# Scan layer of a four-layer network: six of 32 du*B products through ScalarE and TensorE instead of four, other step orders, loops unrolled by four chunks

**Trace summary.** The page is one execution under the profiler, slowest core; times in us unless marked ns, Lnnn a source line. Parts: engine busy times, 40 slices in busy tenths (PEclk is TensorE's granted clock), DMA queues, the critical chain, the costliest instruction groups (busy, mean ns, idle before and its releaser), DMA issues. The chain is left out here.

```text
span 9136.9 us, 154193 instructions
## 1 busy us (share of the span) xinstructions
PE 8111.4 (89%) x42338; PEld 5678.4 (62%) x42338; DVE 7277.9 (80%) x8330; ACT 6100.1 (67%) x10979; POOL 6586.2 (72%) x3188
## 2 busy tenths in 40 slices
PE   9999999887888888888888888888888888888889
PEld 2775577554666566666666666666666666666678
DVE  7003400227999999999999999999999999999986
ACT  1222122337878888788888888878888888888763
POOL 0000000007999999999999999999999999999962
PEclk9999999998999999999999999999999999999999
DMA  0000000343444434434444443443444444444352
GB/s 27 10 18 28 5 14 11 116 132 96 125 123 123 122 122 127 122 123 123 123 128 123 122 124 121 127 123 121 124 125 125 122 122 121 125 126 123 122 172 80
DMA packets 592368, 951.81 MB, mean 104 GB/s; under 512 B 58371, under 2 KB 243687, under 8 KB 582359
## 3 DMA queue, kind: packets, MB, share of 16 engines
q1 hardware_dynamic: 582359, 875.27, 30.2%
q0 software_dynamic: 9216, 67.11, 3.8%
HBM read 778.58 MB, written 96.47 MB: 96 GB/s over the span
## 5 line engine op out<-in xcount | busy, mean ns | idle before, releaser
L1468 POOL TENSOR_TENSOR mm_hc<-mm_h,mm_c 128x1024 f32<-128x1024 f32 x2048 | 4831.7, 2382 | 276.3 <-DVE mm_h L1416 259.7
L1416 DVE TENSOR_TENSOR_SCAN mm_h<-mm_da,mm_carry,mm_p_q 128x512 f32<-128x512 f32 x3072 | 3750.6, 1270 | 0.0
L1118 PEld LDWEIGHTS mm_p_y<-mm_ident,mm_hc 128*128 128x128 f32 x16384 | 1979.2, 145 | 458.3 <-issue 343.3
L1118 PE MATMUL mm_p_y<-mm_ident,mm_hc 128*128 128x128 f32 x16384 | 2210.9, 280 | 3.9 <-POOL mm_hc L1468 3.9
L1282 ACT ACTIVATE mm_da<-mm_dt,mm_a 128x512 f32<-128x512 f32 x3072 | 2045.1, 716 | 12.6 <-DMA mm_dt<-mm_sp_e 7.1
L1394 DVE TENSOR_TENSOR mm_p_q<-mm_du,mm_p_q 128x512 f32<-128x512 f32 x2560 | 1634.1, 687 | 166.3 <-POOL mm_du L1452 100.2
L1406 DVE TENSOR_TENSOR_SCAN mm_h<-mm_p_q,mm_carry,mm_bu 128x512 f32<-128x512 f32 x1024 | 1250.6, 1267 | 0.0
L1459 POOL TENSOR_TENSOR mm_bu<-mm_du,mm_b 128x1024 f32<-128x1024 f32 x512 | 1210.6, 2364 | 11.7 <-DMA mm_b<-bc 9.6
L1078 PE MATMUL mm_p_w<-mm_hs,mm_taps 128*128 128x512 f32 x2048 | 1015.2, 620 | 107.9 <-ACT mm_du_t L1213 105.4
L234 PE MATMUL at_p_all<-at_v,at_probs 128*128 128x257 f32 x4096 | 931.3, 381 | 11.9 <-DVEq L305 11.9
L354 POOL COPY at_qnow<-at_qa 128x512 bf16 x16 | 9.7, 609 | 1256.1 <-PE at_p_all L220 658.6
(11 more groups left out here) (255 smaller groups left out, 10892.9 us busy)
## 6 DMA issues: line engine op xcount, KB each, us to landing
mm_c<-bc SPq DMA_DIRECT2D x2048, 256.0 KB, 3.3
mm_b<-bc SPq DMA_DIRECT2D x512, 256.0 KB, 3.5
mm_dt<-mm_sp_e POOLq DMA_DIRECT2D x64, 1024.0 KB, 8.6
mm_xn<-xn SPq DMA_DIRECT2D x65, 512.0 KB, 5.1
xn<-fc_xn SPq DMA_DIRECT2D x256, 128.0 KB, 2.1
mix<-mm_out SPq DMA_DIRECT2D x128, 256.0 KB, 3.5
co_xo<-mix SPq DMA_DIRECT2D x128, 256.0 KB, 2.9
at_xT<-in_xT SPq DMA_DIRECT2D x4, 2048.0 KB, 10.5
```

Source lines behind the costliest of these rows:

```text
L1118: mm = nc.tensor.matmul(y_block(tb, j), hc[:, k % HB, j, tb * P:(tb + 1) * P], ident_sb[:, :], is_transpose=True, start=False, stop=(k % N ...
L1416: nc.vector.tensor_tensor_scan(h[:, k % 4, j, :], da[:, k % 4, j, :], p_q[:, slot(p, k, j), :], carry[:, p, k, j:j + 1], ALU.mult, ALU.add ...
L1468: nc.gpsimd.tensor_tensor(hc[:, k % HB, :, :], h[:, k % 4, :, :], c_sb[:, k % CRING:k % CRING + 1, :].broadcast_to([P, 2, T]), ALU.mult).t ...
```

**Old kernel.**

- time, median of 3 (lowest to highest): 9124.59 us (9121.99 to 9151.29)
- the profiled execution: 9138.68 us, span 9136.9 us
- granted TensorE clock, mean: 0.961
- busy over the whole span: PE 89%, DVE 80%, ACT 67%, POOL 72%

**Reference program.**

```python
proj = x @ W_in.T
hs, gate = jnp.split(proj, 2, axis=-1)
hs_c = jax.lax.conv_general_dilated(hs.transpose(0, 2, 1), conv_w, (1,), [(D_CONV - 1, 0)], ...)
hs = jax.nn.silu(hs_c.transpose(0, 2, 1) + conv_b)
ssm_in = hs @ W_x.T
dt_r, Bm, Cm = jnp.split(ssm_in, [R, R + N], axis=-1)
dt = jax.nn.softplus(dt_r @ W_dt.T + b_dt)
A = -jnp.exp(A_log)

def step(state, inp):
    dt_t, B_t, C_t, u_t = inp
    dA = jnp.exp(dt_t[:, :, None] * A)
    state = dA * state + dt_t[:, :, None] * B_t[:, None, :] * u_t[:, :, None]
    y = jnp.einsum('bin,bn->bi', state, C_t)
    return (state, y)
...
y = ys.transpose(1, 0, 2) + hs * Dp
y = y * jax.nn.silu(gate)
return y @ W_out.T
```

**Patch.**

- MOVED goes from 4 to 6 steps and POOLED keeps 8, at partly other steps. Owned steps, whose products VectorE makes, go from 20 to 18. The scalings are issued at other steps (SCALE_AT).
- The transposes of the second half of du go to steps 7 and 8 (before: 9 and 10), so that ScalarE empties them ahead of the silu of u at step 9; CONV[3] and the first of them swap numbers.
- The chunk loops of all engines and of the DMA queue run four chunks in one pass (before: two), with the two remaining chunks written out.

```diff
--- before.py
+++ after.py
@@ -767,13 +767,13 @@
     STEPS = 2 * NS
     BR, C0, BCR = 3 * NS, 64, 96
     TB = T // P
-    HS, CONV, DU, YT = (19, 20, 25, 26), (2, 3, 5, 7), ((0, 1), (8, 9)), (17, 18, 4, 6)
+    HS, CONV, DU, YT = (19, 20, 25, 26), (2, 3, 5, 8), ((0, 1), (7, 9)), (17, 18, 4, 6)
     XP, OUT0, OUT1, DT0, GATE0, BT, G = 10, 11, 12, 13, 21, 27, 28
     BANK = [1, 0, 1, 0, 1, 0, 1, 0, 1, 0, 1, 0, 0, 0, 1, 0, 1, 0, 1, 0, 1, 0, 1, 0, 1, 0, 1, 0]
     OLD, OWN = YT[2:] + (OUT0, OUT1), DU[0] + DU[1] + YT[:2]
 
     PIECES = {g: at for g, at in ((DU[0][0], (0, 1)), (DU[0][1], (0, 1)), (CONV[0], (1, 2)), (CONV[1], (3, 2)), (YT[2], (5, 1)),
-                                  (CONV[2], (5, 2)), (YT[3], (6, 1)), (CONV[3], (7, 2)), (DU[1][0], (9, 1)), (DU[1][1], (10, 1)),
+                                  (CONV[2], (5, 2)), (YT[3], (6, 1)), (DU[1][0], (7, 1)), (CONV[3], (7, 2)), (DU[1][1], (8, 1)),
                                   (XP, (11, 2)), (OUT0, (13, 2)), (OUT1, (15, 2)), (DT0, (17, 1)), (DT0 + 1, (18, 1)),
                                   (DT0 + 2, (19, 1)), (DT0 + 3, (20, 1)), (YT[0], (21, 1)), (YT[1], (22, 1)), (HS[0], (23, 1)),
                                   (HS[1], (24, 1)), (GATE0, (25, 1)), (GATE0 + 1, (26, 1)), (GATE0 + 2, (27, 1)),
@@ -781,9 +781,9 @@
     PROLOGUE = list(HS + CONV + (XP, DT0, DT0 + 1, DT0 + 2, DT0 + 3, GATE0, GATE0 + 1, GATE0 + 2, GATE0 + 3, BT))
     FIRST = len(PROLOGUE) + len(HS)
     CRING, BRING = 4, 2
-    POOLED = (2, 5, 10, 14, 16, 19, 23, 26)
-    MOVED = (7, 11, 17, 28)
-    SCALE_AT = {7: 4, 11: 8, 17: 14, 28: 25}
+    POOLED = (2, 6, 10, 14, 18, 20, 23, 26)
+    MOVED = (5, 8, 11, 17, 27, 30)
+    SCALE_AT = {5: 2, 8: 5, 11: 7, 17: 14, 27: 25, 30: 28}
     OWNED = STEPS - len(POOLED) - len(MOVED)
     FILLED = OWNED + 2 * len(MOVED)
     SLOTS = 4
@@ -893,9 +893,13 @@
         def every_chunk(eng, body):
 
             body(0, 0, 0, True, False)
-            with eng.Fori(0, (NC - 2) // 2) as i:
-                body(i * 2 + 1, 1, i, False, False)
-                body(i * 2 + 2, 0, i + 1, False, False)
+            with eng.Fori(0, (NC - 2) // 4) as i:
+                body(i * 4 + 1, 1, i * 2, False, False)
+                body(i * 4 + 2, 0, i * 2 + 1, False, False)
+                body(i * 4 + 3, 1, i * 2 + 1, False, False)
+                body(i * 4 + 4, 0, i * 2 + 2, False, False)
+            for c in range((NC - 2) // 4 * 4 + 1, NC - 1):
+                body(c, c % 2, c // 2, False, False)
             body(NC - 1, 1, NC // 2 - 1, False, True)
 
         def wait_slot(eng, c, k, role):
@@ -974,9 +978,9 @@
             load(1, 1)
             bc_to_dram(None, 0)
             body(0, 0, True, False, True)
-            with sp.Fori(0, (NC - 4) // 2) as i:
-                body(i * 2 + 1, 1, False, False, True)
-                body(i * 2 + 2, 0, False, False, True)
+            with sp.Fori(0, (NC - 4) // 4) as i:
+                for j in range(4):
+                    body(i * 4 + (j + 1), (j + 1) % 2, False, False, True)
             for c in range(NC - 3, NC):
                 body(c, c % 2, False, c == NC - 1, c + 1 < NC)
             for g in range(2):
```

**Effect.** Change in run time: +0.45%.

| | before | after |
|---|---|---|
| median (lowest to highest) | 9124.59 us (9112.88 to 9151.29) | 9175.16 us (9168.5 to 9179.14) |
| ratio after/before, 95% interval | | 1.0045 (1.0031 to 1.006) |
| profiled execution, its span | 9138.68 us, 9136.9 us | 9173.32 us, 9171.4 us |

The kernel became slower by 0.45%; 8988 us were predicted.

What follows compares the result with a forecast made beforehand. VectorE was taken to bound the scan layer, with GpSimd's 98.7 us a chunk as next floor. The gain, 151 - 19 + 5 = 137 us, gave 8988 us, range 8950 to 9055.

Steps and rivals of the forecast that it cites:

- VectorE sets the pace, and two products less save 2.36 us of a chunk: Scan layer: two of 20 products leave VectorE in each chunk, at 1.18 us each; 151 us gained over 64 chunks.
- ScalarE and TensorE stay below VectorE in their totals, so neither lies on the path: Scan layer: ScalarE gets 3.4 us more a chunk, TensorE 2.4; both stay near 93 and 88 us, below VectorE.
- The strongest way to the other side: Scan layer: extra scalings wait for previous transposes, decay or spread late; 2.8 us a chunk lost, 9167 us; slower 0.08.
- 19 us off for waits on GpSimd at the chunk's start: Chunk's start: GpSimd's floor is about 2 us below the new chunk, so VectorE waits more; 0.3 us a chunk lost.
- 5 us gained by the longer loops: Chunk loops: fewer passes, saved mostly on engines that have slack; 5 us counted as gain.

**Why the prediction was wrong.**

**What happened.** The change made the kernel 0.45% slower (9124.59 to 9175.16 us) because the new step orders gave VectorE 2.84 us more of waiting in each of 64 chunks than before, most of it for TensorE, and the removed work was only 2.36 us. With the three places that cause the waits edited and all six products still moved, the kernel took 8943.38 us.

**VectorE sets the pace, and two products less save 2.36 us of a chunk: right.** VectorE was busy 413.10 us of a 423 us stretch before and 404.80 after. Its instructions need 101.24 us of a chunk before and 98.88 after (20 or 18 owned steps of 3.54 us, 12 or 14 others of 2.35, two reads of 1.11).

**ScalarE and TensorE stay below VectorE in their totals, so neither lies on the path: this is the step that failed.** The sum put nothing for waits on them. The totals were right: 359.20 and 372.50 us of 423 against 404.80. But a total says nothing of a single step. VectorE became faster exactly in the moved steps (2.35 us instead of 3.54), which are the steps in which the other two got more to do. The added waits stand at three places:

- *Step 27, 1.45 us a chunk.* The moved step 27 comes straight after step 26, whose product GpSimd makes, so VectorE asks for it one owned step (a step with VectorE's own product) earlier than it asked for 28, which was the moved step before. Its scaling is issued at the same step 25 as before and ended 0.99 us ahead of the scan instead of 4.25. ScalarE was working without a pause there, through the softplus of the next chunk: the exponential, the table load, the logarithm, a second table load. TensorE, in order, waited for the scaling with the spread of B for step 28 behind it, and 1.19 of the 1.45 us are VectorE's wait for that spread. With step 28 moved in place of 27 this wait vanished and the kernel took 9036.3 us. The table load took 1.28 us here (5211.37 to 5212.66). The Trainium skill, "ScalarE: Activation LUTs", What ACT_TABLE_LOAD costs, gives 1283 ns, with which the trace agrees, and a drain of about 1380 ns beside it, which this trace does not show: the exponential ended at 5211.34 and the logarithm started at 5212.66.
- *The read of y, 0.73 to 1.74 us a chunk.* Near a chunk's start TensorE waits for ScalarE to empty the transposed du, on average 3.32 us (before 1.63), and makes the first convolution piece; y comes behind it. After the change the piece shown ran at a granted clock of 0.55, near the lower of its levels (1.2 of 2.4 GHz), and took 3.57 us instead of 1.99. The piece was slow (over 2.6 us) in 56 of 56 chunks, before in 19. The clock had fallen in the kernel before as well, but earlier: behind a wait of 2.28 us for VectorE 16 transposes ran at 0.55, they filled the time ahead of the convolution, and it ran at 1.00. In 35 of 56 chunks before, at least eight transposes ahead of the piece were slow and the piece was not. After the change no transpose there was slow, and the one longer idle stretch lay directly ahead of the convolution. With sixteen more transposes laid into that stretch, work that nobody needs, the piece was slow in 8 of 56 chunks and the kernel took 9093.08 us, 82 less. The idle time alone does not decide: in the kernel with step 28 moved 54 of 56 pieces had at least 2.9 us of it ahead, 33 of these were slow and 21 not, and VectorE lost 1.73 us at the read of y with a slow piece and 0.24 without. The Trainium skill, "TensorE: Matmul & The Clock Gate", HAM oscillation — how this bites in real kernels, describes a matmul kernel whose TensorE waits about 3 to 5 us for DMA between bursts and starts every burst at the lower clock. The changed kernel agrees in 56 of 56 chunks; the 21 pieces at full speed behind 2.9 us or more do not follow it.
- *Steps 6 and 8, 1.45 us a chunk.* Steps 1 to 8 hold the convolution on TensorE. The change put the moved steps 5 and 8 and transposes of the second half of du among its pieces, and TensorE, working without idle time, started the spread for step 9 at 5059.63, when VectorE had already ended its scans of step 8 (at 5059.04). With these transposes of du back at steps 9 and 10 the wait behind step 8 fell from 1.23 to 0.79 us and the kernel took 9140.69 us, 34 less.

One wait went the other way: 0.93 us for the spread of step 18 vanished, as 18 is no longer an owned step.

**The strongest way to the other side** was named as 2.8 us lost in each chunk by work of ScalarE and TensorE that comes late, with 9167 us; 2.84 and 9175.16 were measured. Its mechanism was right in kind, but slower was given a chance of only 0.08. That the size came so near is luck, as no row stood behind the 2.8 us. Its detail was off: the scaling for 27 was late behind the softplus work, not behind the transposes of the scaling before it, and the part of the clock was not in it.

**19 us off for waits on GpSimd at the chunk's start: small, as priced, and not what cost.** VectorE's waits for du, which GpSimd makes, went from 4.0 to 5.6 us in 1000. They stand only where a pass of the loop has just ended; at every other chunk's start VectorE did not wait, and du lay ready 3.16 us ahead before the change and 1.95 after. With loops of four in both, the loss at the chunk's start went from 0.30 to 0.49 us of a chunk, 12 us in all.

**5 us gained by the longer loops: too small.** Alone they made the kernel before 27 us faster (9123.32 to 9096.33).

**What stays open.** Whether the remaining 0.8 us after step 8 come from the moved steps 5 and 8 was not tried, nor why the wait at 27 grew in the run with more transposes, nor what a pass end consists of. What decides whether the clock falls in an idle stretch of 2.9 us is not shown either, nor which part of the change took away TensorE's earlier wait.

**What to carry to other kernels.**

When work is moved from a full engine to two with slack, compare per step, not per stage: for each moved item write down how long before its use the helper ends (here 4.25 us fell to 0.99) and what else stands in the helper's queue in those steps. Keep moved items out of the stretches in which the helpers are already full (here softplus on ScalarE, the convolution on TensorE), and do not put two fast steps of the bound engine in a row behind one late hand-over. Look also at what stands behind an idle stretch of TensorE: here it was transposes with time to spare before, and after the change a convolution that the bound engine waits for, which took almost twice as long.

**What the runs showed of the hardware.**

- TensorE: after 2.95 us idle four matmuls took 3.57 us at a granted clock of 0.55; after 1.28 or 1.20 us idle they took 1.99 and 1.98 us. But after 2.28 us idle 16 transposes ran at 0.55, and in one kernel 21 of 54 pieces behind at least 2.9 us idle were not slow.
- Transposes in the gap were mostly enough to keep the clock: with 16 more of them 48 of 56 pieces were not slow, against none, and the kernel was 82 us faster.
- The end of a loop's pass cost VectorE 1.2 to 1.4 us with a body of two chunks and 1.19 us with one of four; with six moved products it was 1.96 to 2.25 us.
